# Causal attention over 16 heads: rotary steps spread over each pair of heads, stacks in halves, low parts of two key tiles in one GpSimd instruction

**Profiler page.** The page is one execution under the profiler, slowest core; times in us unless marked ns, Lnnn a source line. Parts: engine busy times, 40 slices in busy tenths (PEclk is TensorE's granted clock), DMA queues, the critical chain, the costliest instruction groups (busy, mean ns, idle before and its releaser), DMA issues.

```text
span 862.2 us, 24496 instructions
## 1 busy us (share of the span) xinstructions
PE 779.8 (90%) x9964; PEld 511.4 (59%) x9964; DVE 670.0 (78%) x1609; ACT 485.6 (56%) x849; POOL 664.3 (77%) x716
## 2 busy tenths in 40 slices
PE   2746899999999999999999999999999999999768
PEld 1323466666676666666675667666665666676335
DVE  6875588778877888788878887888788877775674
ACT  7530365655655556556655665566656655666543
POOL 1753499978998898889987998799979997898100
PEclk9975699999999999999999999999999999999978
DMA  9340002030113012210212030303030303000223
GB/s 263 85 110 0 2 2 61 16 76 2 38 40 75 2 26 51 51 26 17 61 26 50 3 75 2 75 2 75 2 75 2 75 3 75 2 3 2 50 63 84
DMA packets 19712, 37.70 MB, mean 44 GB/s; under 512 B 5520, under 2 KB 10768, under 8 KB 19600
## 3 DMA queue, kind: packets, MB, share of 16 engines
q1 hardware_dynamic: 19600, 36.13, 17.6%
HBM read 6.69 MB, written 1.05 MB: 9 GB/s over the span
## 4 chain that ended last, share of the span: by engine, by line
PE 70%; DVE 23%; issue 3%; ACT 3%; POOL 1%; DMA 0%; DVEq 0%; ACTq 0%
PE WK L557 11%; PE ST L582 10%; PE ST L581 10%; PE OO L601 6%; PE OO L603 6%; PE OO L599 6%; DVE MP L1009 5%; DVE WK L1005 4%; DVE WK L1050 3%; DVE XN L1053 2%; PE WK L611 2%; PE WK L545 2%; DVE ON L1028 2%; PE WK L546 1%; PE WK L547 1%
## 5 line engine op out<-in xcount | busy, mean ns | idle before, releaser
L1432 POOL TENSOR_TENSOR PL<-PR 128x512 f16<-128x512 f32 (+3 forms) x640 | 564.5, 913 | 103.4 <-ACT PR L1275 102.0
L1275 ACT ACTIVATE PR<-ST,SC 128x512 f32<-128x512 f32 (+3 forms) x640 | 375.0, 620 | 237.5 <-PE ST L582 135.5
L1009 DVE TENSOR_REDUCE MP<-WK 128x1 f32<-128x512 f32 x384 | 259.8, 686 | 82.4 <-PE WK L557 79.7
L599 PE MATMUL OO<-LS,PR 128*128 128x65 f16 x2176 | 230.9, 192 | 0.9 <-POOL PL L1432 0.7
L557 PE MATMUL WK<-KK,QS 128*128 128x512 f16 (+3 forms) x640 | 225.6, 355 | 6.3 <-DVE XN L1053 3.6
L601 PE MATMUL OO<-LS,PR 128*128 128x64 f16 x2176 | 230.3, 193 | 0.0
L603 PE MATMUL OO<-LS,PL 128*128 128x65 f16 x2176 | 229.8, 192 | 0.0
L582 PE MATMUL ST<-QM,KL 65*128 65x512 f16 (+3 forms) x640 | 224.7, 351 | 0.0
L581 PE MATMUL ST<-QS,KK 128*128 128x512 f16 (+3 forms) x640 | 223.4, 349 | 0.0
L599 PEld LDWEIGHTS OO<-LS,PR 128*128 128x128 bf16 x2176 | 201.7, 97 | 28.6 <-POOL PL L1432 1.4
L601 PEld LDWEIGHTS OO<-LS,PR 128*128 128x128 bf16 x2176 | 200.1, 97 | 23.2 <-issue 0.3
(11 more groups left out here) (234 smaller groups left out, 832.1 us busy)
## 6 DMA issues: line engine op xcount, KB each, us to landing
QS<-SG SPq DMA_DIRECT2D x64, 128.0 KB, 2.3
KK<-SG SPq DMA_DIRECT2D x60, 128.0 KB, 2.3
QM<-SG SPq DMA_DIRECT2D x32, 128.0 KB, 2.4
KL<-SG SPq DMA_DIRECT2D x32, 128.0 KB, 2.4
SG<-COS SPq DMA_DIRECT2D x16, 128.0 KB, 2.3
X<-x SPq DMA_DIRECT2D x4, 256.0 KB, 4.1
COS<-cosT SPq DMA_DIRECT2D x2, 512.0 KB, 10.4
SIN<-sinT SPq DMA_DIRECT2D x2, 512.0 KB, 13.1
```

The costliest lines, as they stand in the source:

```text
L599: pe.matmul(o, PH[:, b, j, ts], LS[:, k0 + j, 0:L + 1], start=(k0 + j + t == 0), stop=False, skip_group_check=True)
L1009: v.tensor_reduce(best, WK[:, bank_of(n), 0:w], AX.X, ALU.max).then_inc(piece_done, 1)
L1275: act.activation(PR[:, g % PBUF, j, n0:CH], ST[:, scores_bank(g - LAG, j), n0:CH], ACT.Exp, scale=SC[:, 0:1]).then_inc(probs_ready, 1)
L1432: pool.tensor_tensor(PL[:, b, j, n0:CH], PR[:, b, j, n0:CH], PH[:, b, j, n0:CH], ALU.subtract)\
```

**Starting point.**

- median of 3 runs: 862.4 us (858.72 to 864.14)
- the profiled execution: 864.03 us, span 862.2 us
- TensorE (PE) busy: 779.8 us, 90%
- VectorE (DVE) busy: 670.0 us, 78%
- GpSimd (POOL) busy: 664.3 us, 77%
- ScalarE (ACT) busy: 485.6 us, 56%

**Computes.**

```python
# x: 1 x 2048 x 128, 16 heads of 64, latent keys and values of 64
q = einsum('bsd,qd->bsq', x, wq)            # -> heads
kv_latent = einsum('bsd,ld->bsl', x, w_kv_down)
k = einsum('bsl,ql->bsq', kv_latent, w_k_up)
v = einsum('bsl,ql->bsq', kv_latent, w_v_up)
q = q * cos + rotate_half(q) * sin
k = k * cos + rotate_half(k) * sin
scores = einsum('bhsd,bhtd->bhst', q, k) / sqrt(64) + causal
out = einsum('bhst,bhtd->bhsd', softmax(scores), v) @ wo.T
```

**Modification.** The eight rotary steps of a pair come one every 3.5 slots, in the order queries of chunks 0 and 1, keys of chunks 0 and 1, queries of chunks 2 and 3, keys of chunks 2 and 3. The stacks are copied in halves of two chunks, each with its own semaphores, and ScalarE and TensorE wait for the half that they touch. For units off the diagonal GpSimd makes the low parts of both key tiles in one instruction. The slots are counted straight through all pairs, so that the work banks and the score banks rotate without a seam, and the rotary work for a ninth pair, with its zeroed weight columns, is gone.

```diff
-START = 5
-ROPE_SLOTS = tuple(5 * k // 2 for k in range(ROPES))
+TOTAL = PAIRS * SLOTS
+ROPE_SLOTS = tuple(7 * k // 2 for k in range(ROPES))
+ROPE_PARTS = ((0, 0), (0, 1), (1, 0), (1, 1), (0, 2), (0, 3), (1, 2), (1, 3))
...
     ahead, at = divmod(w - lag, SLOTS)
-    return (ROPE_SLOTS.index(at), ahead + 1) if w >= lag and at in ROPE_SLOTS else None
+    if w < lag or at not in ROPE_SLOTS or ahead + 1 >= PAIRS:
+        return None
+    return ROPE_SLOTS.index(at), ahead + 1
...
-        def scores_bank(w, j):
-            return (2 * (w % SLOTS) + j - 2 * START) % (2 * SLOTS) % 3
+        def scores_bank(g, j):
+            return (2 * g + j) % 3
...
+            def stack(pair_, slot, half):
+                cs, n = slice(half * 2 * CH, (half + 1) * 2 * CH), pair_ * ROPES + (half + 1) * NCH
+                sp.wait_ge(high_ready, n)
+                if pair_:
+                    sp.wait_ge(scores_ready, 2 * ((pair_ - 1) * SLOTS + (slot + 1) * UNITS))
+                for at, of in STACKS[slot]:
+                    sp.dma_start(QS[at:at + HD // 2, slot, cs], SG[of:of + HD // 2, 0, cs]).then_inc(stacked[slot][half], 16)
...
+            for i in range(PAIRS):
+                more = i + 1 < PAIRS
+                mrow(2 * i, 3)
+                mrow(2 * i + 1, 0)
+                mrow(2 * i + 1, 1)
                 if more:
-                    stack_q(0, i, 1)
-                mrow(i, 1, 2)
+                    stack(i + 1, 0, 0)
+                mrow(2 * i + 1, 2)
+                mrow(2 * i + 1, 3)
                 if more:
-                    stack_k(0, i, 1)
...
+                    stack(i + 1, 0, 1)
+                    mrow(2 * i + 2, 0)
+                    mrow(2 * i + 2, 1)
+                    stack(i + 1, 1, 0)
+                    mrow(2 * i + 2, 2)
+                    stack(i + 1, 1, 1)
...
                 def work(kind, a, e, n):
-                    if len(used) < WORK_BANKS:
-                        was = [use for use in in_order(BODY) if bank_of(use[3]) == bank_of(n)][-1]
-                        pe.wait_ge(*bank_read(*was[:3], i, back=1))
-                        pe.wait_ge(piece_done, i * (2 * MAXES) + PIECES_BEFORE)
-                        pe.wait_ge(mt_copied, i * (2 * NCH) + ROWS_BEFORE)
+                if n >= WORK_BANKS:
+                    pe.wait_ge(*bank_read(*ALL_WORKS[n - WORK_BANKS][:3]))
...
-            for w in (WQH, WQL, WKH, WKL):
-                v.memset(w[:, WCOLS:WCOLS + WB], 0.0)
...
-            def low_of(g, units):
+            def low_of(g):
                 c, k0 = UNIT[g % UNITS]
                 b = g % PBUF
+                if k0 < 4 * c:
+                    pool.wait_ge(probs_ready, 2 * g + 2)
+                    pool.tensor_tensor(PL[:, b, :, :], PR[:, b, :, :], PH[:, b, :, :], ALU.subtract).then_inc(low_probs, 2)
+                    return
                 for j in range(2):
-                    n0 = max(0, k0 + j - 4 * c) * P
-                    pool.wait_ge(probs_ready, 2 * (units + g) + j + 1)
+                    n0 = (k0 + j - 4 * c) * P
+                    pool.wait_ge(probs_ready, 2 * g + j + 1)
```

More of the change, by code:

```diff
@@ L66 @@
 SLOTS = 2 * UNITS
-FIRST_TRANSPOSES = SLOTS - 1 + TURN_LAG
-START = 5
-ROPE_SLOTS = tuple(5 * k // 2 for k in range(ROPES))
+TOTAL = PAIRS * SLOTS
+FIRST_TRANSPOSES = TOTAL - 1 + TURN_LAG
+ROPE_SLOTS = tuple(7 * k // 2 for k in range(ROPES))
+ROPE_PARTS = ((0, 0), (0, 1), (1, 0), (1, 1), (0, 2), (0, 3), (1, 2), (1, 3))
+HALF_STACKED, HALF_STACKED_LOW = 128, 64
 CHUNK_MAXED = {max(p for p, (t, _, _) in enumerate(PIECES) if t // 4 == c): c for c in range(NCH)}
+CHUNK_PIECE = {min(p for p, (t, _, _) in enumerate(PIECES) if t // 4 == c): c for c in range(NCH)}
@@ L88, in works_of_slot, with pieces_of_slot @@
+def pieces_of_slot(w):
+    return [divmod((w + AHEAD) * PER_SLOT + j, MAXES) for j in range(PER_SLOT) if (w + AHEAD) * PER_SLOT < H * MAXES]
+def works_of_slot(w):
+    first, second = [], []
+    for e, p in pieces_of_slot(w - 1):
         if p in CHUNK_MAXED:
             first.append(("mrow", CHUNK_MAXED[p], e))
-    for (e, p), place in zip(pieces(w), (first, second)):
+    for (e, p), place in zip(pieces_of_slot(w), (first, second)):
         place.append(("max", p, e))
     for swapped in range(2):
-        if more and rope_of_slot(w, swapped):
-            k, pairs = rope_of_slot(w, swapped)
-            second.append(("rope", 2 * k + swapped, 2 * pairs))
+        if rope_of_slot(w, swapped):
+            k, pair = rope_of_slot(w, swapped)
+            second.append(("rope", 2 * k + swapped, 2 * pair))
@@ L96, in works_of_slot @@
     for lag, kind in ((TURN_LAG, "turn"), (OUT_LAG, "out")):
         e, u = divmod(w - lag, UNITS)
-        if e >= 0 and e % 2 and (e < 2 or more) and u in CHUNK_END:
+        if 0 <= e < H and e % 2 and u in CHUNK_END:
             first.append((kind, CHUNK_END[u], e))
[L100 to L112, removed]
@@ L115, in in_order @@
-def in_order(uses):
-    return [use for w in uses for place in uses[w] for use in place]
+    return first, second
 PROLOGUE = [("rope", r) for r in range(2 * ROPES)]
@@ L122 @@
     PROLOGUE += [("max", _p)] + ([("mrow", CHUNK_MAXED[_p])] if _p in CHUNK_MAXED else [])
[L124 to L129, removed]
+WORKS, _n = [], len(PROLOGUE)
+for _w in range(TOTAL + OUT_LAG):
+    WORKS.append([])
+    for _place in works_of_slot(_w):
+        WORKS[_w].append([(*use, _n + j) for j, use in enumerate(_place)])
+        _n += len(_place)
+ALL_WORKS = [(kind, a, 0, n) for n, (kind, a) in enumerate(PROLOGUE)]
+ALL_WORKS += [use for places in WORKS for place in places for use in place]
 FFN_AFTER = (16, 17, 18, 20)
@@ L132 @@
 COUPLING_AFTER = (22, 23, 24)
-PIECES_BEFORE = (START + AHEAD) * PER_SLOT
-ROWS_BEFORE = sum(kind == "mrow" for kind, *_ in PROLOGUE + in_order(PEELED))
 def build(nc, x, wqT, wkT, wv, woT, mats, cols, rows, cosT, sinT, out):
@@ L166, in build @@
         SIN = sb("SIN", [P, S])
[L168 to L171, removed]
+        WQH = sb("WQH", [P, WCOLS], F16)
+        WQL = sb("WQL", [P, WCOLS], F16)
+        WKH = sb("WKH", [P, WCOLS], F16)
+        WKL = sb("WKL", [P, WCOLS], F16)
         GGH = sb("GGH", [P, PAIRS * D], F16)
@@ L241, in build @@
         FFN_BANKS = (OU, RS, OU, RS)
-        TURN_BANK, OUT_BANK = (n % WORK_BANKS for *_, n in in_order(LAST)[-2:])
+        TURN_BANK, OUT_BANK = (n % WORK_BANKS for *_, n in ALL_WORKS[-2:])
         SPARE_BANK = WORK_BANKS - TURN_BANK - OUT_BANK
@@ L281, in build @@
         first_stack, second_half = sem("first_stack"), sem("second_half")
-        stacked = [sem("slot0_stacked"), sem("slot1_stacked")]
-        stacked_low = [sem("slot0_low_stacked"), sem("slot1_low_stacked")]
+        first_low = sem("first_low_stacked")
+        stacked = [[sem(f"slot{slot}_half{half}_stacked") for half in range(2)] for slot in range(2)]
+        stacked_low = [[sem(f"slot{slot}_half{half}_low_stacked") for half in range(2)] for slot in range(2)]
         piece_done, best_ready = sem("piece_done"), sem("best_ready")
@@ L364, in stack_k @@
+                    for low in range(2):
+                        sp.dma_start(KK[HD * low + at:HD * low + at + HD // 2, slot, cs], SG[of:of + HD // 2, 2, cs])\
+                            .then_inc(stacked[slot][half], 16)
+                sp.wait_ge(low_ready, n)
                 for at, of in STACKS[slot]:
-                    sp.dma_start(KK[at:at + HD // 2, slot, :], SG[of:of + HD // 2, 2, :]).then_inc(stacked[slot], 16)
-                    sp.dma_start(KK[HD + at:HD + at + HD // 2, slot, :], SG[of:of + HD // 2, 2, :]).then_inc(stacked[slot], 16)
@@ L367, in stack_k @@
-                    sp.dma_start(QM[at:at + HD // 2, slot, :], SG[of:of + HD // 2, 0, :]).then_inc(stacked_low[slot], 16)
-                sp.wait_ge(low_ready, i * (2 * NCH) + (n + 2 * NCH))
+                    sp.dma_start(QS[HD + at:HD + at + HD // 2, slot, cs], SG[of:of + HD // 2, 1, cs])\
+                        .then_inc(stacked[slot][half], 16)
                 for at, of in STACKS[slot]:
-                    sp.dma_start(KL[at:at + HD // 2, slot, :], SG[of:of + HD // 2, 3, :]).then_inc(stacked_low[slot], 16)
@@ L372, in mrow @@
-            def mrow(i, e, c):
-                sp.wait_ge(mt_copied, i * (2 * NCH) + e * NCH + c + 1)
+                    sp.dma_start(QM[at:at + HD // 2, slot, cs], SG[of:of + HD // 2, 0, cs]).then_inc(stacked_low[slot][half], 16)
+                    sp.dma_start(KL[at:at + HD // 2, slot, cs], SG[of:of + HD // 2, 3, cs]).then_inc(stacked_low[slot][half], 16)
+            def mrow(e, c):
+                sp.wait_ge(mt_copied, chunk(e, c) + 1)
                 sp.dma_start(QM[HD:HD + 1, e % 2, c * CH:(c + 1) * CH], MT[:, c % 2, :]).then_inc(mrow_stacked[c % 2], 16)
@@ L398, in _ @@
             for at, of in STACKS[0]:
[L399 to L408, removed]
+                sp.dma_start(KL[at:at + HD // 2, 0, :], SG[of:of + HD // 2, 3, :]).then_inc(first_low, 16)
+            stack(0, 1, 0)
```

(306 more changed lines are left out.)

70 lines of the change are left out of this document (29 added, 41 removed).

**Outcome.** Slower: a run takes 0.7% more time than it did.

| | before | after |
|---|---|---|
| median | 862.12 us (6 runs, 858.72 to 864.14) | 867.23 us (6 runs, 866.62 to 870.49) |
| ratio to before | | 1.007, 95% interval 1.0041 to 1.01 |
| span of the profiled execution | 862.2 us | 865.5 us |

The account below looks back on a forecast made before the run. TensorE was taken to set the pace in seven like pairs. Regaining 12 us of its idle time plus 2 us for the dropped step made 14 us, so 848 us, 8 times in 10 between 836 and 860.

Parts of the forecast that it names:

- at one step in 3.5 slots instead of 2.5 VectorE frees the work banks sooner, and TensorE waits less for it: Rotary steps in the pairs: wider spacing was to cut TensorE's waits for VectorE, within the 12 us of idle time regained.
- Two thirds of 2.6 us of visible idle time in each of seven pairs, 12 us: TensorE in the seven like pairs: of 18 us visible idle time, 12 us was to come back.
- The joint GpSimd instruction: Low parts on GpSimd: 1,024 columns in about 1.9 us instead of 2.08, some 35 us less busy time over 192 units.
- a few us: Gain at the kernel's end from GpSimd's relief, where it runs without pause among rotary steps; it holds 1% of the chain.
- The way to the slower side that the prediction named: Low parts about 0.9 us late, TensorE 0.08 us longer in 192 units, twice the stack transfers: 877 us; over 1% slower 0.07.
- The rotary work for a ninth pair: Rotary step made for a ninth pair: straight counting drops it, saving about 2 us.
- the straight count over all slots: Border between two pairs: counting slots straight through was to drop the stricter waits there; no separate size given.

**Why the prediction was wrong.**

**Main cause.** The kernel was forecast at 848 us and took 867.23 us, 0.7% slower than before, because the spread moved the rotary steps (the work that prepares the next pair of heads) out of places where TensorE waits for VectorE anyway, and into a place where they lengthen such a wait. A pair of heads has 40 slots, one for each unit of scores, and those places are single slots of it. With the old spacing alone put back and all else of the change kept, the kernel took 857.79 us (0.9998 of before, 0.9972 to 1.0024, where the whole change gave 1.007), a pair took 89.8 us instead of 91.3, and the wait of TensorE's transpose of row maxima for VectorE fell from 17.7 to 5.6 us in six pairs (7.6 before the change).

**The step that failed: "at one step in 3.5 slots instead of 2.5 VectorE frees the work banks sooner, and TensorE waits less for it".** The waits for a work bank were the ones meant, and they fell only from 7.5 to 6.1 us in six pairs, while the wait for row maxima, for which the sum had no growth, rose by 10.1 us. VectorE was taken as a load to be levelled, but the waits that grew hang on a short row of work at the end of a chunk of queries: normalise, two maxima, the chunk's maximum, and then TensorE's transpose of it. In slot 12 of a pair that row takes the same 1.9 us before and after. Before, rotary matmuls of 0.44 us stood on TensorE beside it and cost nothing; taken out, they left an idle time (0.96 us visible instead of 0.32) and the slot lasted 3.28 us instead of 3.26. Put into another slot they cost their full length: slot 14 went from 2.03 to 2.68 us. In slot 6 the same holds in part: it became 0.21 us shorter when 0.65 us of rotary matmuls left it. With two steps moved back into slots 6 and 12, these slots did not grow at all and the pair fell from 91.3 to 90.2 us.

The second half of the same error is the last step. Its two VectorE operations (0.69 us each) now run in slots 25 and 26, ahead of that row of a chunk of the second head, and the transpose waits 1.06 us (visible) instead of 0.26. With only the last two steps moved earlier the pair fell to 90.6 us. TensorE did not pass the wait by: no matmul starts during the 1.06 us, and the next one starts 0.13 us behind the transpose. By the Trainium skill, "TensorE: Matmul & The Clock Gate", section "Step-by-step: what each phase is for", matmuls stay in program order and only weight loads are drawn ahead. The trace agrees for the matmuls.

**The sum.** Two thirds of 2.6 us of visible idle time in each of seven pairs, 12 us, were to come back. Nothing came back: TensorE's visible idle time rose to 4.4 us a pair, and the pair from 89.6 to 91.3 us. The chain of waits had shown VectorE on 23% of the span, and it was read as a share that less crowding would shrink; it rose to 32%.

**The joint GpSimd instruction.** It took 1.895 us as forecast (1.9), but the two that it replaces took about 2.0 us together and not 2.08, since they overlapped (six ran in 6.00 us). So the low parts' busy time fell from 564.5 to 539.2 us, 25 us instead of the 35 forecast. That the end would hardly feel it was right, and even "a few us" was too much for the pairs: with two instructions again and the new spacing kept, a pair took 91.3 us as well. The way to the slower side that the prediction named, late low parts and twice the transfers, was not what happened: with both of them kept and the old spacing, a pair took 89.8 us, 0.2 us more than before the change.

**The dropped work and the border.** The kernel's stretches add up to the change of the span (us, from the starts of the first score matmuls in each trace):

```
                               before   after   old spacing, rest of the change
up to the first pair             83.0    80.7    81.1
first pair                       97.7    96.0    97.1
six pairs                       537.7   547.8   539.0
last pair                        78.6    75.4    75.3
after it                         65.2    65.6    65.2
span                            862.2   865.5   857.7
```

The rotary work for a ninth pair was forecast as one step of 2 us. There were two such steps, and the four slots of the last pair that held them lost 3.2 us. That part was right in direction and sized too small. The other part was not right: the straight count over all slots was to drop waits at the border of two pairs, but in the slot behind the border TensorE waited 0.76 us after the change and 0.73 us before it, and with the old spacing a pair gained nothing from the rest of the change.

The 4 us less in the first two rows cannot be put down to the change. From 75 to 100 us, where TensorE was busy for 17.3 to 17.4 us in all three traces, its mean granted clock (1.00 is 2.4 GHz, 0.50 is 1.2 GHz) was 0.57 in the kernel before, 0.86 in the kernel after and 0.73 with the old spacing, and in these three the time up to the second pair is the shorter the higher that clock is. Whether the change has a part in it was not tried alone. Against the median of 25 later runs of the kernel before (859.57 us) the kernel after is 7.7 us slower; as an estimate from the table, 10.1 us lost in six pairs less the 3.2 us of the last leave 6.9 us. Against the same 25 runs the kernel with the old spacing is not measurably faster.

**What to carry to other kernels.**

Before moving filler work, find the waits that it fills: take a slot's length with and without it, and count the work as free only where the slot does not grow. A queue that runs in order is judged by what stands ahead of the row of work that another engine waits for, not by its mean load. Here an engine with 1% of the chain of waits gave nothing back when it was relieved of 25 us.

**What the runs showed of the hardware.**

Timing in the body repeats to about 0.1 us a pair: six pairs of the kernel after took 91.3 or 91.4 us each, while whole runs of the kernel before spread over 856.46 to 864.25 us. In the pairs TensorE's granted clock was 1.00 (2.4 GHz). Over a whole run of the kernel before it was 0.972 in the six of 25 below 857.3 us and 0.964 in the two above 863.8 us. So single slots of two traces could be compared to some hundredths of a microsecond, and differences of 0.2% of the whole, which timed runs hardly resolve, were plain in the length of a pair. Two GpSimd instructions that follow each other overlapped by about 40 ns (1.041 us each, six in 6.00 us), so the mean of one overstates what joining two of them saves.
